# Router logits of a gated attention and expert block: operand roles of the gate matmuls exchanged

**Profiler page.** How to read it: one execution, slowest core, us unless ns; L and a number is a source line. 1 busy time by engine, 2 the same in 40 slices (tenths; PEclk the granted TensorE clock), 3 DMA queues, 4 the chain that set the end, 5 groups by cost and what they waited for, 6 DMA issues and landing times.

```text
span 1265.2 us, 31807 instructions
## 1 busy us (share of the span) xinstructions
PE 1135.3 (90%) x9176; PEld 973.0 (77%) x9270; DVE 1036.7 (82%) x3994; ACT 911.3 (72%) x2192; POOL 591.2 (47%) x968
## 2 busy tenths in 40 slices
PE   4799999999999999999999999999999999999886
PEld 3687777887777787777787777788777778777774
DVE  3768888888888888888888888888888888888873
ACT  2777777887777778777778777788777777877663
POOL 3654445545445545434555444554544554544310
PEclk8979999999999999999999999999999999999998
DMA  5100101110001110101110010111000011010000
GB/s 155 44 13 31 32 20 33 33 33 17 33 17 33 33 33 17 33 17 33 33 33 25 25 33 17 33 33 33 17 33 17 33 33 33 17 33 17 11 10 17
DMA packets 39788, 37.77 MB, mean 30 GB/s; under 512 B 3256, under 2 KB 39760, under 8 KB 39760
## 3 DMA queue, kind: packets, MB, share of 16 engines
q1 hardware_dynamic: 39760, 37.43, 9.4%
HBM read 29.02 MB, written 8.39 MB: 30 GB/s over the span
## 4 chain that ended last, share of the span: by engine, by line
PE 76%; DVE 11%; issue 9%; ACT 2%; DVEq 1%; DMA 1%; SPq 0%; POOL 0%; ACTq 0%; POOLq 0%
PE bank L440 23%; PE bank L379 14%; PE bank L393 10%; PE bank L370 8%; PE bank L402 8%; DVE neg_s L869 4%; PE bank L361 3%; PE bank L436 2%; PE bank L422 2%; DVE mix L914 2%; PE bank L504 2%; PE bank L423 2%; DVE oT_lo L814 2%; DVE o_sum L893 1%; DMA w_nat<-in_L_ffn_combine_w_dram 1%
## 5 line engine op out<-in xcount | busy, mean ns | idle before, releaser
L638 ACT ACTIVATE e_q<-neg_s,neg_max 128x128 f32<-128x128 f32 x1024 | 323.1, 398 | 29.3 <-DVE neg_max L869 29.3
L914 DVE SCALAR_TENSOR_TENSOR mix<-act_e,w_tok,mix 128x256 f32<-128x256 f32 x448 | 266.0, 650 | 6.0 <-ACT act_e L655 6.0
L440 PE MATMUL bank<-ew_hi,x2T_hi 128*128 128x512 f32 x512 | 250.8, 490 | 0.0
L869 DVE CUSTOM_DVE_ANT_0 neg_s<-bank,cst 128x128 f32<-128x128 f32 x1024 | 229.8, 284 | 25.4 <-PE bank L393 24.8
L876 DVE TENSOR_TENSOR e_lo<-bank,e_hi 128x512 f16<-128x512 f32 x256 | 176.1, 688 | 48.0 <-ACT e_hi L645 46.7
L655 ACT ACTIVATE act_e<-bank 128x512 f32<-128x512 f32 x256 | 152.1, 595 | 80.1 <-PE bank L440 79.1
L440 PE MATMUL bank<-ew_hi,x2T_lo 128*128 128x512 f32 x512 | 203.4, 397 | 0.0
L440 PE MATMUL bank<-ew_lo,x2T_hi 128*128 128x512 f32 x512 | 202.0, 394 | 0.0
L645 ACT ACTIVATE e_hi<-bank 128x512 f16<-128x512 f32 x256 | 152.3, 595 | 51.5 <-PE bank L402 48.5
L1073 POOL TENSOR_SCALAR k_round<-k 128x512 fp32r<-128x512 f32 x32 | 19.9, 622 | 346.5 <-ACT k L701 346.5
L402 PE MATMUL bank<-cst,e_q 128*128 128x128 f32 x1024 | 156.7, 276 | 4.6 <-DVE e_lo L876 4.6
(11 more groups left out here) (139 smaller groups left out, 2926.3 us busy)
## 6 DMA issues: line engine op xcount, KB each, us to landing
x_in<-in_x_dram SPq DMA_DIRECT2D x32, 256.0 KB, 2.7
c_in<-in_ctx_dram SPq DMA_DIRECT2D x32, 256.0 KB, 2.8
x_res<-in_x_dram SPq DMA_DIRECT2D x32, 256.0 KB, 2.9
out_dram<-y SPq DMA_DIRECT2D x32, 256.0 KB, 2.1
w_nat<-in_L_ffn_expert_w_dram SPq DMA_DIRECT2D x8, 256.0 KB, 4.9
w_nat<-in_L_xattn_wq_dram SPq DMA_DIRECT2D x1, 256.0 KB, 5.2
w_nat<-in_L_xattn_wk_dram SPq DMA_DIRECT2D x1, 256.0 KB, 5.6
w_nat<-in_L_xattn_wv_dram SPq DMA_DIRECT2D x1, 256.0 KB, 5.8
```

Of the source, the lines that this page charges most:

```text
L440: last = mm(bank[:, :], l, r, start=False, stop=n == len(terms) - 1)
L638: last = nc.scalar.activation(e_q[:, u % 4, j, :], neg_s[:, u % 4, j, :], ACT.Exp, bias=neg_max[:, u, j:j + 1], scale=-1.0)
L869: last = v.tensor_tensor_reduce(neg_s[:, u % 4, j, :], S[u % 2][:, j * P:(j + 1) * P], causal, -1.0, 3.4e38, ALU.add, ALU.min, accum_out=n ...
L914: ins = v.scalar_tensor_tensor(out=mix[:, s, :], in0=term, scalar=w, in1=mix[:, s, :], op0=ALU.mult, op1=ALU.add)
```

**Old kernel.**

| what | value |
|---|---|
| time, median of 3 runs | 1266.71 us (1266.27 to 1267.51) |
| the profiled execution's own time | 1267.02 us |
| its span in the trace | 1265.2 us |
| mean granted TensorE clock | 0.942 |
| PE (TensorE matmul) busy | 1135.3 us, 90% |
| PEld (TensorE weight load) busy | 973.0 us, 77% |
| DVE (VectorE) busy | 1036.7 us, 82% |
| ACT (ScalarE) busy | 911.3 us, 72% |
| POOL (GpSimd) busy | 591.2 us, 47% |
| chain that ended last | PE 76%, DVE 11%, issue 9%, ACT 2% |

**Computes.**

```python
# x, ctx: (64, 128, 256) float32
x = x + tanh(g_xattn) * attention(layernorm(x), ctx, ctx)   # 16 heads of 16, causal within 128 tokens
tokens = layernorm(x)
logits = einsum('bsh,eh->bse', tokens, gate_w)               # 8 experts: the part that is changed
probs = softmax(logits)
top2_w, top2_idx = top_k(probs, 2)
expert_out = silu(einsum('nh,edh->ned', tokens, expert_w) + expert_b)   # all 8 experts
mixed = sum(take(expert_out, top2_idx) * top2_w)
x = x + tanh(g_ffn) * einsum('bsd,ed->bse', mixed, combine_w)
```

**Change tried.** The tokens become the stationary operand and the first eight columns of the gate's weights stream, once for each of the two sequences. The logits arrive as tokens x experts, and VectorE reads them from PSUM where the matmuls put them. The ScalarE copy, the two transposes, the tile between them and two semaphores are gone. The order of the rest on every engine stays.

```diff
             def router_logits(p):
 
                 pe.wait_ge(x2l_ready, p + 1)
-                for n, (l, r) in enumerate(((gw_hi, x2T_hi), (gw_hi, x2T_lo), (gw_lo, x2T_hi))):
-                    for kc in range(KC):
-                        last = mm(G1[:, 0:256], l[:, kc, :], r[:, kc, :, :],
-                                  start=n == 0 and kc == 0, stop=n == 2 and kc == 1)
+                for s in range(2):
+                    terms = [(l[:, kc, s, :], r[:, kc, 0:NE])
+                             for kc in range(KC) for l, r in ((x2T_hi, gw_hi), (x2T_hi, gw_lo), (x2T_lo, gw_hi))]
+                    for n, (l, r) in enumerate(terms):
+                        last = mm(G1[:, s * NE:(s + 1) * NE], l, r, start=n == 0, stop=n == len(terms) - 1)
                 last.then_inc(gl_done, 1)
-
-            def transpose_logits(p):
-                pe.wait_ge(lgT_ready, p + 1)
-                for s in range(2):
-                    last = nc.tensor.transpose(G1[:, s * P:(s + 1) * P], lgT[:, s, :], ident)
-                last.then_inc(gt_done, 1)
...
                 if on[3]:
-                    pe.wait_ge(lgT_ready, p3 + 1)
-                    transpose_logits(p3)
                     expert_unit(p3, 1)
...
-            def logits_out(p):
-                act.wait_ge(gl_done, p + 1)
-                wait(act, gt_done, p)
-                nc.scalar.activation(lgT[:], G1[:, 0:256].rearrange("p (s t) -> p s t", s=2),
-                                     ACT.Copy).then_inc(lgT_ready, 1)
...
-                if on[3]:
-                    logits_out(p3)
...
             def router_max(p):
-                dve.wait_ge(gt_done, p + 1)
-                lg = G1[:, 0:256].rearrange("p (s t) -> p s t", s=2)[:, :, 0:NE]
+                dve.wait_ge(gl_done, p + 1)
+                lg = G1[:, 0:2 * NE].rearrange("p (s e) -> p s e", s=2)
                 v.tensor_reduce(r_max[:], lg, AX_X, ALU.max, negate=True).then_inc(rmax_ready, 1)
```

More of the change, by code:

```diff
@@ L152, in flamingo_block @@
         x2T_lo = sb("x2T_lo", [P, KC, 2, P], F32R)
-        lgT = sb("lgT", [P, 2, P])
         r_max = sb("r_max", [P, 2])
@@ L245, in flamingo_block @@
         gl_done = sem("gl_done")
-        lgT_ready = sem("lgT_ready")
-        gt_done = sem("gt_done")
         rmax_ready = sem("rmax_ready")
```

**Effect.** Change in run time: +0.32%.

The changed kernel takes 1270.24 us (median of 20 runs, 1268.27 to 1273.21) against 1266.71 us before (median of 20): ratio 1.0032, 95% interval 1.0025 to 1.0038. It is 3.5 us slower, where 9 us had been forecast. The profiled execution took 1271.44 us, with a span of 1269.6 us.

A forecast was written before the change was run, and what follows sets the result against it. TensorE was taken to bound the steady loop: 12 x 0.115 us = 1.4 us added against 1.01 us removed, 0.35 us a step, 11 us in 32 steps, less a little at the block's ends: 9 us, 1275.5 us, range 1260 to 1284 us.

The forecast's parts named there:

- the loads set the pace: Logits block on TensorE: twelve 8-column matmuls are paced by their fp32r stationary loads, 0.115 us each, 1.4 us together.
- The extra time per step: TensorE's logits block: 1.4 us of new matmuls against 1.01 us removed, 0.35 us more per step, 11 us in 32 steps.
- the copy and VectorE's wait lie beside the path: ScalarE's copy of the logits and VectorE's wait for the transposes are off the chain of waits; removing them gives nothing.
- what TensorE gains or loses moves the step one to one: Before VectorE's reciprocal, which waits 0.76 us a step for TensorE: any TensorE time gained or lost there shifts the step equally.
- The way to the other side: Logits block: fp32r loads about 55 ns apart, block 0.7 us, 0.3 us less, kernel about 1256 us; faster by over 0.2%: 0.19.
- The risk that nearly empty matmuls lower the clock: Logits block: twelve nearly empty matmuls could look like idling, lowering the clock a few microseconds each step, costing more than the block.

**Why the prediction missed.**

**The main cause of the outcome.** The change lengthens a step at full clock by 0.38 us, 0.33 us of it in the block of the logits, because twelve small matmuls, each with its load of a 128x128 fp32r stationary, start 0.112 us apart and take longer than the six wide matmuls and two transposes that they replace. In the steady loop all of that is given back by TensorE's clock: a low stretch, 3.4 us at 1.2 GHz, that came in every step now comes in every second one. The two cancel: the steps were 37.55 us and are 37.84 and 37.26 us in turn, the mean of 28 steps being 37.53 us in both kernels. With the idle time ahead of the low stretch filled by useless matmuls in both kernels, the change costs 10.4 us (1247.46 to 1257.87 us); without the fill 3.5 us.

**That the loads set the pace: right in the time that they take.** The prediction took 115 ns for each load, from the recorded length of the fp32r load, 189 ns, less the 70 ns of a 16-bit load's record that are hidden when such loads follow one another; that leaves 119. The timeline of the changed kernel (start, length):

```profile
760.86 0.25 PE L503 MATMUL bank<-gw_hi,x2T_hi 128*128 128x8 f32 x1
760.97 0.25 PE L503 MATMUL bank<-gw_lo,x2T_hi 128*128 128x8 f32 x1
...
762.09 0.25 PE L503 MATMUL bank<-gw_hi,x2T_lo 128*128 128x8 f32 x1
762.21 0.39 PE L433 MATMUL bank<-ebias,bias_sel 128*128 128x512 bf16 x1
```

Twelve starts take 762.21 - 760.86 = 1.35 us, 0.112 us each, with only 8 columns to stream. In the kernel before, matmuls of 49 columns on 16-bit weights start 0.027 us apart. That the loads, and not some fixed time of such a matmul, set the pace is not shown by itself: no run has one without the other. The Trainium skill, page "TensorE: Matmul & The Clock Gate", section "LDWEIGHTS (loading the stationary operand)", puts the time of a load in ns at its columns divided by 1.2, which is 107 ns for 128 columns; the 112 ns of the trace are close to it. The same page, section "Weight-path perf modes — Fast Weight Load (FWL) and DoubleRow", says that the faster load gains nothing on fp32 weights; the 112 ns here against 27 ns with 16-bit weights fit that for fp32r.

**The extra time per step, 0.35 us less a little at the ends of the block: nearly right.** (Its own terms give 12 x 0.115 - 1.01 = 0.37 us.) In the two kernels with the idle time filled, from the first matmul of the logits to the bias matmul of the second expert unit, the changed kernel is 0.33 us longer, and the whole step 0.38 us. Nothing came back at the ends of the block. Where 9 us had been forecast, the kernels with the idle time filled differ by 10.4 us, and their traces by 10.6 us in 28 steps.

**That the copy and VectorE's wait lie beside the path and give nothing: not contradicted.** Adding 0.22 us to TensorE in the kernel before, with copy and transposes kept, was given back as well (1.4 us of 7 us show), and with the idle time filled the forecast built on this nearly came out.

**That what TensorE gains or loses moves the step one to one: the step that failed.** The reason given was that VectorE's reciprocal waits 0.76 us for TensorE in each step, which it still does after the change. But the rule was read from a chain in which each step had its low stretch, and that stretch was taken as fixed. It isn't. In the kernel before it came in every step and cost 0.66 us there (37.55 us against 36.89 us with the idle time filled). In the changed kernel it costs 37.84 - 37.26 = 0.58 us, but only in every second step, 0.29 us a step. So 0.37 us a step came back, against the 0.38 us that the change adds. With 0.22 us added to the kernel before, three steps in four have a low stretch, 0.44 us a step, and 0.22 us came back. TensorE itself loses more by it, 2.90 against 1.68 us in the output projection alone, but part of that is absorbed: in a step at full clock TensorE comes to its next transposes early and waits 0.6 us for VectorE's mixture:

```profile
747.13 0.66 PE L358 MATMUL bank<-cst,mix 128*128 128x128 f32 x4 [0.59 <-DVE mix L896]
```

Where no step of the loop has a low stretch, the rule does hold: with the idle time filled, 0.33 us more in the block made the step 0.38 us longer, and six matmuls fewer made it 0.70 us shorter.

**Where the 3.5 us are.** In the two profiled executions, 4.4 us apart, the 28 steps from about 104 to about 1155 us take the same time within 0.1 us. The changed kernel is 1.1 us behind when they begin. It loses 0.3 us in the next step, 2.4 us in the last one, which has 10.2 us at half clock where the kernel before has 6.8 us, and 0.7 us in the tail. That the ends alone make the 3.5 us is read from one pair of traces, and what they do in other runs was not seen. So that the kernel came out slower at all, as forecast, is partly luck: the steady loop, on which the forecast was built, did not move.

**The way to the other side: wrong, and would not have paid.** The prediction's faster case supposed loads 55 ns apart, 0.3 us less in each step and 1256 us. Loads are 112 ns apart. And when the block was made 0.67 us shorter, by leaving half of it out, which is about the 0.7 us of that case, the kernel took 1268.27 us: the low stretch doubled to 6.8 us in every second or third step and stayed in the others. With the idle time filled the same halving brought 21 us (1257.87 to 1236.47 us).

**The risk that nearly empty matmuls lower the clock: did not come.** The granted clock stays at 1.00 through the block. It was the idle time of 2.3 us, the same length before and after, that the low stretches followed.

What stays open: why the low stretch lets certain steps be. The kernel before, the changed one, the one with 0.22 us added and the one with half a block differ by up to 37.27 - 36.57 = 0.70 us of full-clock work in a step, and all have a mean step of 37.53 or 37.54 us, so the repeat of the loop and the moments at which the clock changes seem to hold each other. What the chip looks at was not measured.

**What to carry to other kernels.**

Before costing a change by the chain of waits, see whether each turn of the loop has a stretch at half clock behind an idle time of TensorE. If so, time added to or taken from the loop can be swallowed, and the number to compare is a version with the idle time filled: here 10.4 us and 21 us stood where the plain kernels showed 3.5 us and 2 us. The filled kernels were also the faster ones. And before exchanging the operands of a matmul to stream only a few columns, count the matmuls with their loads: on fp32r weights each of 8 columns took 0.112 us here, nearly as long as one of 256 columns (0.12 us), and there were twelve in place of six and two transposes.

**What was not expected of the hardware.**

- Filling an idle time of 2.3 us with eight matmuls whose results nobody reads took the kernel before from 1266.88 us (its median on that chip) to 1247.46 us, 1.5%, more than the change would have brought even in the prediction's faster case. The Trainium skill, page "TensorE: Matmul & The Clock Gate", section "HAM oscillation — how this bites in real kernels", tells of a loop that falls to half clock in every turn, behind a wait for DMA of about 3 to 5 us; in the kernel before it is every turn too, though TensorE idles for only 2.3 us, and after the change it is every second turn.
- A loop seems able to lock to the clock. Four kernels with unequal work per step, at full clock 0.22 us more, 0.38 us more and 0.3 us less than the first, all settled at 37.53 or 37.54 us a step, by having a low stretch in three of four steps, in every second, or one in every step that is twice as long in every second or third.
